# The third layer's experts of a decoder: sorting rows by an inverted permutation, gathering them per block, weights kept in SBUF

**Profile.** One profiled execution on the slowest core, in us unless ns is written; L12 is line 12 of the kernel. 1 busy time (PEld: TensorE's weight loads), 2 busy tenths in 40 slices (PEclk: granted clock), 3 DMA queues, 4 the chain that ended last, 5 costly groups with the idle time before them and its releaser, 6 DMA issues. The chain is left out here.

```text
span 4397.2 us, 90180 instructions
## 1 busy us (share of the span) xinstructions
PE 3371.4 (77%) x29623; PEld 2547.2 (58%) x29623; DVE 2676.7 (61%) x5579; ACT 2406.0 (55%) x9469; POOL 2082.2 (47%) x2524
## 2 busy tenths in 40 slices
PE   7969869778889899981989727375999937397366
PEld 4646545567768688861656514364888724265266
DVE  5857769856656566658868774143666526588212
ACT  5959834444434377760449611143787827397154
POOL 3534269879934233321645307302666428454443
PEclk8979989989989899995989859798999969698588
DMA  6013300100000000000000331584000024200076
GB/s 94 2 29 50 41 24 1 43 7 1 1 31 2 5 5 5 4 3 6 3 8 12 66 66 53 146 244 125 20 20 19 11 66 152 49 2 2 27 258 240
DMA packets 381100, 213.48 MB, mean 49 GB/s; under 512 B 215752, under 2 KB 357335, under 8 KB 379397
## 3 DMA queue, kind: packets, MB, share of 16 engines
q1 hardware_dynamic: 347030, 172.49, 15.6%
q0 software_dynamic: 12544, 25.39, 1.9%
q10 hardware_dynamic: 21120, 10.49, 0.8%
HBM read 156.61 MB, written 54.30 MB: 48 GB/s over the span
## 5 line engine op out<-in xcount | busy, mean ns | idle before, releaser
L2066 POOL TENSOR_TENSOR l1x_Sx<-l1x_Sx,l1x_sm 128x512 f32<-128x512 f32 x128 | 133.1, 1039 | 290.4 <-DVE l1x_sm L2241 290.4
L2081 POOL DMA_INDIRECT l3a_parts<-l2f_results,l2f_idx x128 | 132.1, 1032 | 256.9 <-SPq L2052 232.5
L2326 ACT ACTIVATE l1x_Sx<-l1x_Sx,l1x_nmx 128x128 f32<-128x128 f32 x512 | 199.2, 394 | 33.5 <-DVE l1x_nmx L2235 33.5
L2326 ACT ACTIVATE l3a_Sx<-l3a_Sx,l3a_nmx 128x128 f32<-128x128 f32 x512 | 199.3, 396 | 32.2 <-DVE l3a_nmx L2235 32.2
L2066 POOL TENSOR_TENSOR l3a_Sx<-l3a_Sx,l3a_sm 128x512 f32<-128x512 f32 x128 | 133.4, 1042 | 170.3 <-DVE l3a_sm L2241 168.7
L3144 POOL DMA_INDIRECT l2f_sorted<-l2f_XS,l2f_idx x128 | 124.7, 974 | 150.1 <-SPq L2770 108.5
L1060 PEld LDWEIGHTS l0f_acc<-l0f_d_xk,l0f_d_Z 128*128 128x128 f32 x1024 | 124.7, 191 | 114.0 <-POOL l0f_d_Z L1028 113.0
L507 ACT ACTIVATE l2x_Pr<-l2x_S,l2x_nmx 128x128 f32<-128x128 f32 x512 | 183.1, 418 | 0.5 <-DVE l2x_nmx L443 0.5
L944 ACT ACTIVATE l0x_Pr<-l0x_S,l0x_nmx 128x128 f32<-128x128 f32 x512 | 181.0, 402 | 3.5 <-DVE l0x_nmx L861 2.6
L507 ACT ACTIVATE l3f_Pr<-l3f_S,l3f_nmx 128x128 f32<-128x128 f32 x512 | 182.3, 406 | 0.0
L507 ACT ACTIVATE l0a_Pr<-l0a_S,l0a_nmx 128x128 f32<-128x128 f32 x512 | 182.0, 402 | 0.5 <-DVE l0a_nmx L443 0.5
(11 more groups left out here) (708 smaller groups left out, 11851.2 us busy)
## 6 DMA issues: line engine op xcount, KB each, us to landing
l3f_b_W<-in_l3f_we SPq DMA_DIRECT2D x72, 514.0 KB, 5.4
l2f_b_W<-in_l2f_w SPq DMA_DIRECT2D x160, 192.0 KB, 3.0
l3x_Mb<-l3x_dram_max SPq DMA_DIRECT2D x32, 512.0 KB, 4.2
l2f_sorted<-l2f_blank SPq DMA_DIRECT2D x1, 10400.0 KB, 62.2
l2f_b_xb<-l2f_sorted SPq DMA_DIRECT2D x40, 260.0 KB, 3.3
l2f_results<-l2f_b_ys ACTq DMA_DIRECT2D x40, 256.0 KB, 3.8
l3f_sorted<-l3f_blank SPq DMA_DIRECT2D x1, 4680.0 KB
l3f_b_xb<-l3f_sorted SPq DMA_DIRECT2D x18, 260.0 KB, 5.6
```

Source lines behind the costliest of these rows:

```text
L2066: pool.tensor_tensor(quad(Sx, s, q), quad(Sx, s, q), bcast_in(sm[:, s, 4 * q:4 * q + 4], P), ALU.mult).then_inc(w_done, 1)
L2081: pool.indirect_dma_start(parts[:, b % 4, i, :], None, rows[:, :], bass.IndirectOffsetOnAxis(idx[:, i, b:b + 1], 0), bounds_check=rows.sha ...
L2326: ins = nc.scalar.activation(Sx[:, s, h, :], Sx[:, s, h, :], ACT.Exp, bias=nmx[:, s, h:h + 1], accum_out=sm[:, s, h:h + 1])
```

**Old kernel.**

| | us |
|---|---|
| median of 3 runs | 4400.9 |
| lowest and highest run | 4399.59, 4417.81 |
| span of the profiled execution, first to last instruction | 4397.2 |

**Computes.**

```python
logits = flat.astype(jnp.float32) @ router_w.T + router_bias
scores = jax.nn.softmax(logits, axis=-1)
topk_scores, topk_idx = jax.lax.top_k(scores, TOPK)
topk_scores = topk_scores / jnp.clip(topk_scores.sum(axis=-1, keepdims=True), 1e-12, None)
h = jax.nn.silu(jnp.einsum('nd,ehd->neh', flat, gate_w)) * jnp.einsum('nd,ehd->neh', flat, up_w)
expert_out = jnp.einsum('neh,edh->ned', h, down_w)
sel = jnp.take_along_axis(expert_out, topk_idx[:, :, None], axis=1)
out = (sel * topk_scores.astype(flat.dtype)[:, :, None]).sum(axis=1)
out = out + jax.nn.silu(flat @ sgate_w.T) * (flat @ sup_w.T) @ sdown_w.T
```

**Patch.** The expert stage becomes three blocks, and the loads start inside `normalise_all`.

`sort_and_share` holds logits, routing, assignment and the shared expert in one block. The normed rows go to DRAM once (`rows`, 2 MB), and all experts' weights come into SBUF (`W`) by one DMA. TensorE walks 32 units of the shared expert: unit u has the 4 products of gate and up of a group of 512 tokens with one quarter of the hidden size, in fixed places between them the counting (u = 10), the ranking (u = 11) and the owners (u = 15). ScalarE makes silu and copies the other half out of PSUM, GpSimd multiplies the two and adds each group's result to `x_sbuf`. VectorE does the routing alone; running sums are made by a scan instruction. A token's four rows are found by the 8-highest instruction on the selected positions instead of by the order of experts. The inverse of the permutation (which token stands in each of the 160 x 128 slots) comes from 128 products: for each tile of places, VectorE makes a 128x128 one-hot of the row within the block and a 128x160 one-hot of the block times the token number, and TensorE accumulates their product in PSUM (`inv`), eight per unit from u = 16 on, with eight buffers of each one-hot.

`gathered_blocks` walks over the 160 blocks with GpSimd gathering 128 rows per block by an indirect DMA with `inv` (eight buffers). TensorE turns the rows, reads the block's owner into a register, makes gate and up in one 256-column product with the turned rows stationary, turns the hidden values, and makes the result in one 128-column product. ScalarE copies the turned rows, makes silu and copies the result out; VectorE multiplies and copies the turned hidden values, and in between works out each token's weights (`C.l2f_weight`). SP stores the results, four blocks at a time, unweighted.

In the attention that follows, each gathered part is multiplied by its weight and added to `x_sbuf` in one instruction, four per tile, each waiting for the one before. `experts_sum` is gone, and so are the blank rows, the copies into `XS` and the scatter; `route`, `assign_rows` and `expert_blocks` stay for the fourth layer.

```diff
+        parts["iota"] = np.broadcast_to(np.arange(160), (P, 160))
...
-                    nc.vector.tensor_reduce(total[:, :], parts[:, b % 4, :, :].rearrange("p i c -> p c i"), AXX,
-                                            ALU.add).then_inc(totalled, 1)
-                    wait(dve, totalled, b + 1)
-                    nc.vector.tensor_tensor(tile_of(X, b), tile_of(X, b), total[:, :], ALU.add).then_inc(joined, 1)
+                    for i in range(4):
+                        wait(dve, joined, 4 * b + i)
+                        nc.vector.scalar_tensor_tensor(tile_of(X, b), parts[:, b % 4, i, :], weight[:, i, b:b + 1], tile_of(X, b),
+                                                       ALU.mult, ALU.add).then_inc(joined, 1)
...
+def sort_and_share(nc, C, sems, tag, X, XN, XT, wr, bias, wg, wu, wd, W, experts, k, blocks, rows, weights, idx, sel, share,
+                   inv, owner):
...
+                sp.dma_start(rows.rearrange("(b p) c -> p b c", p=P), XN[:, :].rearrange("p (b c) -> p b c", c=DM)).then_inc(stored, 16)
+                sp.dma_start(W[:, :, :], weights.rearrange("e p n -> p e n")).then_inc(stored, 16)
+                sp.wait_ge(stored, 32)
...
+                at["chosen"] = chain.steps
+                step(nc.vector.tensor_tensor, share, sel, s[:, :, :], ALU.mult)
+                dve.wait_ge(count_mm, 1)
+                chain.add(nc.vector.tensor_copy(by_tile[:, :, :], L[:, :].rearrange("p (b e) -> p e b", e=experts)))
+                at["counted"] = chain.steps
+                step(nc.vector.tensor_tensor_scan, flat(run), ends_mask[:, :], flat(by_tile), 0.0, ALU.mult, ALU.add)
+                step(nc.vector.tensor_tensor, eq[:, :, :], bcast_in(run[:, :, NB - 1], NB), bcast_mid(C.steps, experts), ALU.is_gt)
+                step(nc.vector.tensor_reduce, held[:, :], eq[:, :, :], AXX, ALU.add)
+                step(nc.vector.tensor_tensor_scan, ends[:, :], ends_mask[:, 0:experts], held[:, :], 0.0, ALU.mult, ALU.add)
+                step(nc.vector.tensor_tensor, first[:, :], ends[:, :], held[:, :], ALU.subtract)
+                for c in range(2):
+                    chain.add(nc.vector.tensor_scalar(below[:, c, :], ends[:, :], C.rank[:, c:c + 1], None, ALU.is_le))
+                step(nc.vector.tensor_reduce, owner_col[:, :], below[:, :, :], AXX, ALU.add)
+                step(nc.vector.tensor_scalar, owner_col[:, :], owner_col[:, :], float(experts - 1), float(W.shape[2]), ALU.min, ALU.mult)
+                at["owned"] = chain.steps
...
+                step(nc.vector.tensor_tensor, cum[:, :, :], by_token(run), L[:, :].rearrange("p (b e) -> p b e", e=experts), ALU.add)
+                step(nc.vector.tensor_tensor, cum[:, :, :], cum[:, :, :], sel, ALU.mult)
+                chain.wait()
+                for b in range(NB):
+                    chain.add(nc.vector.max(top[:, b, :], cum[:, b, :]))
+                chain.wait()
+                chain.add(nc.vector.tensor_scalar(idx[:, :, :], top[:, :, 0:k].rearrange("p b i -> p i b"), -1.0, 0.0, ALU.add, ALU.add))
+                places = idx[:, :, :].rearrange("p i b -> p (i b)")
+                step(nc.vector.tensor_scalar, whole[:, 0, :], places, 7, None, ALU.arith_shift_right)
+                chain.add(nc.vector.tensor_scalar(whole[:, 1, :], places, 127, None, ALU.bitwise_and))
+                chain.wait()
+                chain.add(nc.vector.tensor_copy(lo[:, :], whole[:, 1, :]))
+                chain.add(nc.vector.tensor_copy(hi[:, :], whole[:, 0, :]))
+                chain.wait()
+                for t in range(k * NB):
+                    wait(dve, inv_mm, t - 7)
+                    nc.vector.tensor_scalar(at_row[:, t % 8, :], C.iota[:, 0:P], lo[:, t:t + 1], None, ALU.is_equal).then_inc(row_done, 1)
+                    nc.vector.tensor_scalar(at_block[:, t % 8, :], C.iota[:, 0:blocks], hi[:, t:t + 1], ids[:, t % NB:t % NB + 1],
+                                            ALU.is_equal, ALU.mult).then_inc(block_done, 1)
+                dve.wait_ge(owner_mm, 1)
+                dve.wait_ge(inv_mm, k * NB)
+                chain.add(nc.vector.tensor_copy(owner[:, :], O[0:1, 0:2 * P]))
+                chain.add(nc.vector.tensor_copy(inv[:, :], O[:, 256:256 + blocks]))
...
+                def up(u):
+                    wait(pe, silu_done, u - 1)
+                    wait(pe, up_done, u - 1)
+                    rhs = XT[:, (u // 4) * 512:(u // 4 + 1) * 512]
+                    nc.tensor.matmul(G[u % 2][:, :], wg[:, u % 4, :], rhs, start=True, stop=True)
+                    nc.tensor.matmul(U[u % 2][:, :], wu[:, u % 4, :], rhs, start=True, stop=True).then_inc(gu_mm, 1)
+
+                def down(u):
+                    wait(pe, h_done, u + 1)
+                    wait(pe, yc_done, u // 4)
+                    for c in range(4):
+                        mm = nc.tensor.matmul(Y[:, c * P:(c + 1) * P], h[:, u % 2, c * P:(c + 1) * P], wd[:, u % 4, :],
+                                              start=(first_of(u) and c == 0), stop=(u % 4 == 3), skip_group_check=True)
+                    mm.then_inc(y_mm, 1)
...
+                def invert(t):
+                    pe.wait_ge(row_done, t + 1)
+                    pe.wait_ge(block_done, t + 1)
+                    nc.tensor.matmul(O[:, 256:256 + blocks], at_row[:, t % 8, :], at_block[:, t % 8, :],
+                                     start=(t == 0), stop=(t == k * NB - 1), skip_group_check=True).then_inc(inv_mm, 1)
...
+                per = k * NB // (units // 2)
+                for u in range(units + 1):
+                    if u < units:
+                        up(u)
+                    if u == 10:
+                        counts()
+                    if u == 11:
+                        ranks()
+                    if u == 15:
+                        owners()
+                    if u >= units // 2 and u < units:
+                        for t in range(per * (u - units // 2), per * (u - units // 2 + 1)):
+                            invert(t)
+                    if u >= 1:
+                        down(u - 1)
...
+                for u in range(units + 2):
+                    if u == 2:
+                        act.wait_ge(steps, at["shifted"])
+                        nc.scalar.activation(s[:, :, :], s[:, :, :], ACT.Exp).then_inc(exp_done, 1)
+                    if u < units:
+                        gate(u)
+                    if u >= 5 and u % 4 == 1:
+                        result(u // 4 - 1)
...
+                    pool.tensor_tensor(h[:, u % 2, :], sg[:, u % 2, :], us[:, u % 2, :], ALU.mult).then_inc(h_done, 1)
...
+def gathered_blocks(nc, C, sems, tag, rows, inv, W, owner, Ys, blocks, k, experts, sel, share, weight):
...
+                for j in range(blocks):
+                    wait(pool, xt_mm, j - 7)
+                    pool.indirect_dma_start(xb[:, j % 8, :], None, rows[:, :], bass.IndirectOffsetOnAxis(inv[:, j:j + 1], 0),
+                                            bounds_check=NB * P - 1, oob_is_err=False).then_inc(x_in[j % 8], 16)
...
+                def turn(j):
+                    wait(pe, x_in[j % 8], 16 * (j // 8 + 1))
+                    wait(pe, xt_done, j - 1)
+                    nc.tensor.transpose(T[j % 2][:, 0:P], xb[:, j % 8, :], C.ident).then_inc(xt_mm, 1)
+                    at[j % 4] = pe.value_load(owner[0:1, j:j + 1], min_val=0, max_val=(experts - 1) * width)
+
+                def hidden(j):
+                    wait(pe, xt_done, j + 1)
+                    wait(pe, h_done, j - 1)
+                    nc.tensor.matmul(G[j % 2][:, 0:2 * P], xT[:, j % 2, :], columns[:, bass.ds(at[j % 4], 2 * P)],
+                                     start=True, stop=True).then_inc(u_mm, 1)
+
+                def turn_hidden(j):
+                    wait(pe, h_done, j + 1)
+                    wait(pe, ht_done, j - 1)
+                    nc.tensor.transpose(H[j % 2][:, 0:P], h[:, j % 2, :], C.ident).then_inc(ht_mm, 1)
+
+                def down(j):
+                    wait(pe, ht_done, j + 1)
+                    wait(pe, y_done, j - 1)
+                    nc.tensor.matmul(Y[j % 2][:, 0:P], hT[:, j % 2, :], columns[:, bass.ds(at[j % 4] + 2 * P, P)],
+                                     start=True, stop=True).then_inc(y_mm, 1)
...
+                def product(j):
+                    wait(dve, silu_done, j + 1)
+                    wait(dve, ht_mm, j - 1)
+                    nc.vector.tensor_tensor(h[:, j % 2, :], sg[:, j % 2, :], G[j % 2][:, P:2 * P], ALU.mult).then_inc(h_done, 1)
+
+                def copy_hidden(j):
+                    wait(dve, ht_mm, j + 1)
+                    wait(dve, y_mm, j - 1)
+                    nc.vector.tensor_copy(hT[:, j % 2, :], H[j % 2][:, 0:P]).then_inc(ht_done, 1)
...
+            normalise_all(nc, C, sems, "l2f_n", X, XN, turned=XT, beside=load)
+            sort_and_share(nc, C, sems, "l2f_s", X, XN, XT, wr[:, :], rb[:, :], wg, wu, wd, W, E, K, BLOCKS, rows, d["l2f_w"],
```

(19 more changed lines are left out.)

376 lines of the change are left out of this document (247 added, 129 removed).

**Outcome.** Change in run time: -2.3%.

The kernel after takes 4307.9 us in the median of 4 runs (4299.5 to 4314.2), the kernel before in the same session 4408.6 (4399.6 to 4417.8): a ratio of 0.977, with a 95% interval of 0.9747 to 0.9793. The forecast was 4275 with a range of 4245 to 4340. The profiled execution of after has a span of 4297.7 us (before 4397.2), 99.5 less.

What follows compares the result with a forecast made beforehand. Limits differed by stretch: VectorE's routing, TensorE's shared expert, GpSimd's scatters, DMA in the blocks. The attention's first gather moves from 3027.5 to 2902, -125.5: span 4397.2 to 4271.7, plus 3.7 for the median, 4275; range 4245 to 4340.

Steps and rivals of the forecast that it cites:

- Loads inside normalising: Start of the expert stage: about 4.7 of 7.4 us waiting go; weights and rows take 35 to 50 us, hidden.
- Units 0 to 10 and the way to the one-hots: Shared expert and routing: counts at 2573.7 after 36 us plus 1.7, then 22 us on VectorE to the first one-hot, 2595.7.
- The scan: VectorE's running sum before the one-hots: 2.3 us, taken from one strided instruction, between a plain 1.22 and the replaced 11.3.
- One-hots: 128 pairs and products in units 16 to 31: VectorE 67 to 88 us, TensorE 76; 82 taken, ending at 2677.7.
- The meetings with GpSimd: In units 16 to 31, GpSimd's operations hold up VectorE's one-hots: 1.3 us a unit, 21 us in sixteen units.
- Rival B: Routing and one-hots: VectorE and GpSimd block each other more than counted, +25 us, 4300; chance 15%.
- The blocks: 160 gathered blocks: GpSimd's 1.31 us a gather decides, TensorE's register read is hidden; 208 us, 221 with the ends, to 2902.
- rival A: Blocks: TensorE's register read stands in the way, 0.87 + 0.78 = 1.65 us a block, +54 us, 4329; chance 20%.
- The blocks are bound by DMA: Third layer's blocks in the kernel before: DMA the limit, 243 GB/s at 0.85 of the engines, 192 KB of weights a block.
- The attention's join: Weights applied in the attention: 0.2 us a tile more on VectorE, 6 us if uncovered; 0 taken.
- Rival C: Blocks: the array stands still at reads and its clock falls, 2.5 us a block, +192 us, 4467; chance 8%.
- Rival D: One-hots late by a whole phase, the sort does not overlap: TensorE idles some 20 us, 4295; chance 2%.

**Why the prediction was right, and the steps that were not.**

*Loads inside normalising.* Right. The idle time before normalising fell from 7.40 to 2.69, the 4.7 us of the forecast. The start moved by 2.3 only, from 2503.34 to 2501.03, since the stage before ended 2.4 us later in this execution (2498.34 for 2495.94); the stage's start differs by more than that between executions of one kernel. Rows and weights, 8.4 MB, moved faster than the 243 GB/s taken and were in by 2552, 27 us after their issue and long before use:

```profile
2501.03 6.28 DVE L2514 BATCH_NORM_STATS2 l2f_n_stat<-x_sbuf 128x6 f32<-128x128 f32 x32 [2.69 <-PEq L117]
```
```profile
2524.90:2545.03 20.13, 19.62 (x77) 16.00 (x78) 4.63 (x5) 3.36 (x6) 2.28 (x3) 0.58 0.98 318
```

*Units 0 to 10 and the way to the one-hots.* Counts 3.2 us late, of which 2.3 are the start; the rest of the way 19.8 us where 22 stood. The prediction's own terms add up to 15.5 + 2.3 + 3 = 20.8, so a good part of this miss is a slip in the sum. The scan, a new instruction, took 2.28 where 2.3 was taken, so the neighbour in kind was the right choice between 1.22 and 11.3. The Trainium skill (DVE: opcode table, instruction layouts, handler registers and perf-mode slots, section 6) says half throughput; 2.13 us for 1024 is the estimate worked out from it. The trace agrees on the slope: 1024 elements take 2.29 and 32 take 0.22, 2.09 ns an element, with some 0.15 us beside it that the estimate doesn't have.

*One-hots: 82 us forecast, 81 measured,* VectorE busy 80.3 of 83 and TensorE 78.1. The meetings with GpSimd were counted at the right size: pairs at 0.476 alone are 61 us, in after 81, so they cost 20 us, for 21 written down. That the 82 fits is in part luck: VectorE's own part was put at 67 us and is 61, and of the 21 for the meetings only 15 were charged. Another term was too small: from the last pair to the first gather it is 8.4 us where 4 stood. The Trainium skill (SBUF — State Buffer, Who interferes with whom) has the later one fully blocked; the lines of at_row, 0.274 in the median and 1.368 at most beside a GpSimd product of 1.34, and no more than 0.288 with GpSimd idle, agree. Rival B (+25) was wrong: the long routing instructions met GpSimd too, but before the counts this fell into VectorE's 8.6 us of waiting.

*The blocks: the step that failed.* The text took 1.31 a block because the queue would run ahead of the read. It does not: without the read the gathers came 1.317 us apart instead of 1.372 and TensorE waited for rows, so the read holds G. The read stood in series between T and G, as rival A had it, but at 0.47 us and not 0.78: 0.51 + 0.54 + 0.10 + 0.23 = 1.38 instead of A's 1.65, so that A's end of 4329 was too late as well. The 0.78 had come from SyncE's period less the DMA instruction, which holds more than the read. The size was near at hand: 0.27 for the load in the earlier trace rows, with the arithmetic and the check that the trace has on the same line (shown above) 0.27 + 0.15 + 0.02 = 0.44, and 0.87 + 0.44 = 1.31 is no longer below GpSimd's pace but level with it, with nothing yet for handovers. All this is the pace, 11.2 of the 22.9 us. The other 11.7 lie behind the last gather, where the sum had 12 us (4 of them for the last block through all engines) and 23.7 came. It had no queue of blocks standing at that point; a TensorE slower than GpSimd makes one (14.4 us from the last gather to the last transposition, 3.0 with both causes gone). The slow reads of one row in the last blocks, 4.5 us by themselves, stood in no rival.

*"The blocks are bound by DMA" was wrong,* though it changed no term of the sum. 243 GB/s at 0.85 looked like a bound; with a third of the weights' bytes the stage was as long. SyncE's reads, with the arithmetic and the check behind each, held it. The move of the weights to SBUF took nothing from the blocks' time: first to last transposition is 230.7 us now (2688.8 to 2919.5) and was 216.2. The change's whole gain lies ahead of them, 112.5 us from 2801.3 to 2688.8, where the permutation is inverted under the shared experts' products instead of scattered behind them; 14.5 us are given back in the blocks. With 162.5 us from reading four owners at once, before's own blocks are faster than any of after's, which GpSimd holds at 1.305.

*The attention's join:* first gather -98.7, span -99.5. It costs nothing that these distances show, as forecast. *Rival C:* the granted clock was 1.00 in the steady blocks; no trace of it. *Rival D:* the one-hots began 1.0 us after their forecast and TensorE waited 4.9 us for them in all; the sort did overlap.

**What to carry to other kernels.**

A DMA share of 0.85 was no bound here: the queue that issued the transfers set the pace. So look at the issuing engine's timeline before calling a stage bound by transfers, add the sequencer's own instructions (register load, arithmetic, check) to its engine's sum, and try a run with fewer bytes. Reading four registers with one load, without the assertion, was worth 54 us in the kernel before for a few lines, more than half of what the large change brought. Where one engine is slower than the one that feeds it, count the filled buffers that stand when the last input is out: here the tail fell from 23.7 to 11.6 us when they were gone. An idle gap that closes need not shorten anything: VectorE's wait fell by 7.2 us, TensorE had the same 142 to 143 us of work as before, and the first gather came no earlier.

**What was not expected of the hardware.**

A load of four registers costs hardly more than one of one: 0.332 us for 0.301 on TensorE, 0.297 for 0.273 on SyncE. Gathers whose 128 indices are equal keep the 16 DMA engines busy to 0.94 for 75 GB/s; with 128 different rows it is 0.30 for 87. An index beyond the bound saves transfers (0.18) but no time on GpSimd. With fewer instructions in the issuing queue the DMA engines moved 327 GB/s in the blocks before, so that the 243 / 0.85 = 286 taken for their rate was low.
